# One table word for GpSimd's two counts, and wider address loads for TensorE, in a four-layer graph network

## The edit

GpSimd's two counts of a column are put into one word: `ring * 8192 + end`. VectorE makes these words with one operation over one row of the table, for which the row with `ring` is loaded a second time, to the partition on which `end` lies. GpSimd loads 16 such words at once and takes them apart with a shift and two masks. TensorE loads its two address rows 16 words at a time, every sixteenth step, and no longer 8 every eighth. A wait of VectorE for the table's store is replaced by its wait for the table's load.

```diff
-STEPW, VIRTW, BATCH = 8, 16, 4
+STEPW, VIRTW, BATCH = 16, 16, 4
+ENDS = 8192
...
+        ringrow = cmps[:, :, :].rearrange("p a b -> p (a b)")[32:33, 0:2 * VPAD].bitcast(I32)
...
-            sp.wait_ge(tab_loaded, 16 * 9)
+            sp.wait_ge(cmp_used, 3 * CG + VC)
+            sp.dma_start(ringrow, virt_rows.rearrange("(q c) p -> q (c p)", q=3)[1:2, :]).then_inc(tab_loaded, 16)
+            sp.wait_ge(tab_loaded, 16 * 10)
...
-            pool.wait_ge(tab_loaded, 16 * 9)
+            pool.wait_ge(tab_loaded, 16 * 10)
+            pool.wait_ge(mark_made, 1)
...
             def mark(k, j, it):
                 if j == 0:
-                    held["end"], held["ring"] = words(32, k + 1, BSTEPS), words(64, k, NEV + EPRE)
-                pool.wait_ge(events_done, held["ring"][j] & 255)
-                pool.wait_ge(step_done, held["end"][j] & 8191)
+                    held["mark"] = words(32, k + 1, (NEV + EPRE + 1) * ENDS)
+                pool.wait_ge(events_done, held["mark"][j] >> 13 & 255)
+                pool.wait_ge(step_done, held["mark"][j] & (ENDS - 1))
                 pool.sem_inc(column_done, 1)
...
-            act.wait_ge(tab_loaded, 16 * 9)
+            act.wait_ge(tab_loaded, 16 * 10)
...
-            pe.wait_ge(tab_loaded, 16 * 9)
+            pe.wait_ge(tab_loaded, 16 * 10)
...
+            v.wait_ge(tab_loaded, 16 * 10)
+            both_(out=virttab[32:33, 1:VPAD], in0=ringrow[:, 0:VPAD - 1], scalar=float(ENDS), in1=virttab[32:33, 1:VPAD],
+                  op0=ALU.mult, op1=ALU.add).then_inc(mark_made, 1)
+            v.wait_ge(mark_made, 1)
             v.wait_ge(key_copied, 10)
-            v.wait_ge(tab_stored, 48)
```

## What the kernel has to compute

```python
edge_index = jnp.stack([src, dst])           # 206,250 edges sorted by dst, 6,250 nodes, 64 features
h = relu(layernorm(x)); x = x + attention_over_edges(h, edge_index)        # layer 0
h = relu(layernorm(x)); x = x + graph_convolution(h, src, dst)             # layer 1
h = relu(layernorm(x)); x = x + edge_mlp_messages(h, edge_attr, src, dst)  # layer 2
h = relu(layernorm(x)); x = x + gated_graph(h, src, dst, edge_type)        # layer 3, four steps
# layers 1 and 3 need, of every edge type: sum over edges of h[src], per dst
agg = jax.ops.segment_sum(h[src], dst, num_segments=n)
```

## Baseline

| | |
|---|---|
| time, median of 3 (lowest, highest) | 16,587.61 us (16,586.49, 16,602.9) |
| profiled execution: time, span | 16,586.16 us, 16,584.4 us |
| granted TensorE clock over the span | 0.792 |
| span / busy PE, DVE, ACT, POOL | 71%, 40%, 21%, 38% |
| matmuls of `count` (L1081) | 4,859, the last near 4,220 us |
| chain that ended last: POOLq L749 | 10% of the span |
| 390 to 4,050 us: busy PE, DVE, ACT, POOL | 1,680, 2,453, 1,285, 0 us |

### Its profile

How to read it: one execution, slowest core, us unless ns; L and a number is a source line. 1 busy time by engine, 2 the same in 40 slices (tenths; PEclk the granted TensorE clock), 3 DMA queues, 4 the chain that set the end, 5 groups by cost and what they waited for, 6 DMA issues and landing times.

```text
span 16584.4 us, 311796 instructions
## 1 busy us (share of the span) xinstructions
PE 11817.6 (71%) x67022; PEld 7551.9 (46%) x67023; DVE 6555.0 (40%) x30913; ACT 3439.7 (21%) x9727; POOL 6294.5 (38%) x6084
## 2 busy tenths in 40 slices
PE   2444444444688886877677676777668999999999
PEld 2222222222577775455555555555546444444443
DVE  6666666666444445233333333333332000000000
ACT  1333333333111111022222222222221000000000
POOL 2000000000477775188888888888860000000000
PEclk8555555555555555899999999999987999999999
DMA  2222222222222222633333333333354989989898
GB/s 93 79 85 81 82 84 84 78 86 89 64 50 51 50 50 53 222 42 41 41 41 42 41 41 41 42 41 41 41 39 174 345 322 348 341 331 342 330 343 306
DMA packets 1177918, 2115.01 MB, mean 128 GB/s; under 512 B 404316, under 2 KB 1020527, under 8 KB 1076671
## 3 DMA queue, kind: packets, MB, share of 16 engines
q1 hardware_dynamic: 828198, 1822.92, 31.4%
q0 software_dynamic: 348960, 284.02, 12.9%
HBM read 1647.55 MB, written 458.86 MB: 127 GB/s over the span
## 4 chain that ended last, share of the span: by engine, by line
PE 33%; POOL 25%; issue 22%; POOLq 11%; DVE 5%; DMA 2%; ACT 1%; DVEq 1%; SPq 0%; ACTq 0%
POOL G L466 18%; PE ps L1365 13%; POOLq L749 10%; PE ps L1370 7%; POOL reverse L781 6%; PE ps L1081 5%; DMA reverse<-SD,sidx 2%; DVE hots L1685 1%; PE ps L1307 1%; DVE hots L1684 1%; DVE hots L1683 1%; POOL scatter_hold L780 1%; PE ps L1168 1%; ACT stagebuf L810 1%; PE ps L410 0%
## 5 line engine op out<-in xcount | busy, mean ns | idle before, releaser
L1081 PE MATMUL ps<-hots 128*128 128x392 f16 x4859 | 1778.6, 477 | 2112.7 <-ACT stagebuf L810 800.7
L781 POOL DMA_INDIRECT reverse<-SD,sidx x1660 | 2650.9, 1597 | 389.9 <-issue 378.7
L1365 PE MATMUL ps<-chunk,feat 128*128 128x512 f16 (+1 forms) x10192 | 2279.0, 375 | 14.4 <-DVE feat L2000 13.4
L1081 PEld LDWEIGHTS ps<-hots 128*128 128x128 f16 x4859 | 677.3, 139 | 2974.9 <-issue 2915.9
L810 ACT ACTIVATE stagebuf<-ps 128x392 f32 x3248 | 1376.8, 522 | 2546.0 <-POOLq L762 2543.9
L466 POOL DMA_INDIRECT G<-kv_table,idx x1660 | 1676.6, 1010 | 493.9 <-issue 493.6
L466 POOL DMA_INDIRECT G<-h_table,idx x1660 | 1652.5, 995 | 493.6 <-issue 488.8
L464 POOL TENSOR_TENSOR hold_out<-hold_in 128x1 f32<-128x1 f32 x166 | 79.3, 478 | 4435.9 <-DMA idx<-index_table 4434.5
L1854 DVE TENSOR_TENSOR acc<-acc,ps 128x132 f32 x1660 | 484.7, 292 | 3123.5 <-PE ps L1231 3106.1
L1683 DVE TENSOR_SCALAR hots<-count_lo,key_lo 128x128 f16<-128x128 f16 x4859 | 1196.8, 246 | 1291.6 <-PE ps L1084 1290.4
L1228 PE MATMUL ps<-MS,OH 128*128 128x128 f32 x3320 | 779.1, 318 | 1282.3 <-ACT SD L872 1276.5
(11 more groups left out here) (392 smaller groups left out, 17874.6 us busy)
## 6 DMA issues: line engine op xcount, KB each, us to landing
chunk<-adj SPq DMA_DIRECT2D x720, 1792.0 KB, 9.0
adj<-stagebuf SPq DMA_DIRECT2D x406, 784.0 KB, 5.2
chunk<-adj SPq DMA_DIRECT2D x60, 1232.0 KB, 7.4
G<-in_edge SPq DMA_DIRECT2D x1660, 32.0 KB
G<-kv_table,idx POOLq DMA_INDIRECT x1660, 2.5
G<-h_table,idx POOLq DMA_INDIRECT x1660, 2.5
reverse<-SD,sidx POOLq DMA_INDIRECT x1660
reverse<-acc SPq DMA_DIRECT2D x4, 3225.0 KB, 20.0
```

The lines of the kernel that those rows point to most:

```text
L781: nc.gpsimd.indirect_dma_start(reverse[j % R], bass.IndirectOffsetOnAxis(sidx[:, j:j + 1], 0), SD[:, j % R, :], None, compute_op=ALU.add). ...
L1081: nc.tensor.matmul(ps[:, bass.ds(held["to"][j % STEPW], 2 * COMBS)], hots[:, j % BRING, 0:P], hots[:, j % BRING, P:P + 2 * COMBS], start=F ...
L1365: nc.tensor.matmul(bank[k % 2][:, 0:cols], feat[0][:, hi, 0:2, :].rearrange("p a d -> p (a d)"), columns(chunk4, i % DRING, m, cols), star ...
```

## Expected

In the building stage VectorE sets the floor, but GpSimd's table loads lie on the chain. 16,588 - 274 + 30 = about 16,340 us; TensorE stopping less often behind a full ring makes it 16,320 us, range 16,150 to 16,450 us.

## Measured

The edit hardly moved the run time (+0.27%).

The changed kernel takes 16,633.32 us (median of 16 runs, 16,611.47 to 16,640.0) against 16,586.48 us of the kernel before (16 runs): ratio 1.0027, 95% interval 1.002 to 1.0035. It is slower by 47 us. The profiled execution has a span of 16,630.1 us at a granted clock of 0.796.

A forecast was written before the change was run, and what follows sets the result against it.

The forecast's parts named there:

- GpSimd's part: Building stage, GpSimd's table loads: dropping the 1.24 us load of each pair saves 203 x 1.35 = 274 us.
- The extra register operation: GpSimd, one per column: costs 32 ns, hides behind ScalarE's copies except at a round's ends; 10 to 20 us back.
- TensorE's part: TensorE's wider address loads: 75 us back against perhaps 60 us gained, called level.
- The growth of a load: TensorE's two remaining address loads: each grows by 0.25 us, estimated from ScalarE's 16-word load at 1.02 us.
- Both terms: TensorE's address loads: longer loads give 75 us back, half of 304 rounds on the path; removed loads gain perhaps 60 us.
- the removed loads: TensorE, two loads in sixteen steps: they stood where it mostly waited for VectorE anyway; perhaps 60 us gained.
- The sentence on the other side: TensorE's one long stall outlasts the ring's eight one-hots, 1 us in each of 304 rounds: 16,650 us; slower, chance 0.04.

## Review

### Why the prediction was wrong

The prediction said 16,320 us, faster with a chance of 0.91; the kernel takes 16,633 us and is slower by 47 us. Point by point:

**GpSimd's part was right.** The claim was that of each pair of loads the cheap one of 1.24 us goes and the one of 7 us stays, 203 times, for a net gain of 244 to 264 us. In the changed kernel the load that is left has a median of 7.06 us, and all loads of GpSimd together take 1,423 us where they took 1,705 us. With this part alone the kernel took 16,328 us, 258 us less than before. The extra register operation (35 ns per column) was not timed alone; a gain of 258 us leaves no room for more of it than was forecast.

**TensorE's part was called level, and that step failed.** The wider address loads were taken to cost about 75 us and to give 60 us back. Put on top of GpSimd's part they cost 305 us (16,328 to 16,633 us), and that is why the change is slower in all. Two things were wrong in the step. In what follows a round is sixteen steps, numbered 0 to 15; TensorE waits at steps 0, 4, 8 and 12 for the next four one-hots (VectorE makes one for each step, in a ring of eight buffers) and for a free bank (one of the eight that it adds into and ScalarE empties), and loads its addresses before step 0 and, where the loads are 8 wide, again before step 8.

The first is the two sizes. The growth of a load was taken from ScalarE's load at 0.25 us. The three loads ahead of a round lasted 1.17, 0.59 and 0.76 us (medians by place) and now 1.17, 1.11 and 1.28 us: 0.52 us for eight more words, twice as much. From first to last they take 3.89 us for 2.86 us, or 6.75 us for 5.01 us in the 145 of 304 rounds in which a GpSimd load is under way. Summed over the stage, the pause before step 0 grew by 485 us (forecast: 75) over the kernel with GpSimd's part alone, and the time at step 8 fell by 413 us (forecast: 60). Both terms were several times too small, and it is luck that they nearly cancel: 72 us are left. As far as the loads themselves go, "level" was not far off.

The second is the main cause, and it was left out of the sum: **without the pause before step 8, TensorE takes sixteen one-hots in a row, and only eight can lie ready.** The forecast said that the removed loads stood where TensorE mostly waited for VectorE anyway. The traces say otherwise. With GpSimd's part alone the last one-hot needed at step 8 had been ready for at least 1.3 us in 302 of 303 rounds: TensorE waited there for its loads, and VectorE used that time to get ahead. TensorE takes a step in 0.35 us and VectorE needs 0.53 us to make one. At the start of every round after the first all eight one-hots are ready, in the kernel before and in the changed one alike, so the pause before step 0 was already long enough to fill the ring, and its growth (from 3.5 to 4.9 us, medians from matmul to matmul) only makes VectorE stand longer (2.31 us in one such pause of the changed kernel). The difference comes in the middle of the round: at step 8 six one-hots are ready with the second pause, and only the four that are needed without it (medians). In the changed kernel TensorE starts 299 of 303 times at step 8, and 246 of 303 times at step 12, 0.22 to 0.24 us behind the end of the one-hot that it needs: 71 + 193 = 264 us of waiting (the steps' own 0.35 us taken off). With GpSimd's part alone one start of all these had so short a distance.

The 305 us are then: 264 us of waiting for one-hots; 114 us more of waiting for a free bank at step 12, in 53 rounds (187 us and now 301 us); nothing more from the loads at steps 0 and 8, whose 72 us are the wait for one-hots at step 8; and some 70 us back in the other steps. The wait adds to the time in full, because TensorE and not VectorE is the slower of the two over a round: with GpSimd's part alone the medians of TensorE's sixteen steps add up to about 10.2 us, and VectorE makes sixteen one-hots in 8.4 us.

**The profile's own view hides it.** The table of waits puts 105 us to VectorE's one-hots and 1,017 us to ScalarE's copies in the changed kernel, since it names what ended last before a start, and in a burst ScalarE ends a copy every 0.4 us. With GpSimd's part alone it errs the other way: it puts 655 us to the one-hots, although at step 8, where TensorE stood in every round, the needed one had been ready for 1.3 us and more and the loads ended later. That this is how the view comes to its sums is a reading of the trace. The fixed distance of 0.23 us behind the one-hot is what tells the cases apart.

**What shows that it is the ring.** With sixteen one-hot buffers and nothing else the changed kernel took 16,264 us, 370 us less, with loads as long as before; no start at step 8 or 12 stood at 0.23 us any more, and VectorE's idle time fell from 1,361 to 974 us. The same sixteen buffers with loads 8 wide gave nothing (16,334 us beside 16,328 us), so it is not the longer loop of VectorE either, which comes with the deeper ring in both. A ring of eight was enough for two bursts of eight and not for one of sixteen. Two parts of the 370 us are not explained by it: about 100 us at step 0, whose cause is open, and 18 us in the twelve steps without a wait, which go with the higher granted clock. The wait for a bank at step 12 did not go with the deeper ring (314 us).

A slower clock is no rival: TensorE's granted clock, 1,000 to 3,000 us, was 0.56 with GpSimd's part alone, 0.60 in the changed kernel and 0.64 with sixteen buffers.

**The sentence on the other side was nearly the case.** It named TensorE's long pause outlasting the eight one-hots, at 1 us in each of 304 rounds, and 16,650 us. Measured: 305 us / 304 = 1.0 us a round, and 16,633 us. It had the ring and the price; that the price fits so well is in part luck, since 264 us are the wait for one-hots and the rest is a sum of other gains and losses, and the pause outlasted the ring before the change as well. Its chance, 0.04, was far too low. A row of the profile before could have raised it: VectorE waits 1,267 us for TensorE in 536 pieces, so its ring already ran full in the pauses, and there was no stock beyond eight for a longer burst.

**What stays open.** In the kernel before, with GpSimd's two loads left in, TensorE's wider loads cost 137 us and not 305 us (16,723 us). The wait for one-hots is the same there, 67 + 192 = 259 us. The difference lies at steps 0, 4 and 8, which by the sums over the stage cost 48, 63 and 52 us less than on top of GpSimd's part. That the longer rounds of GpSimd hide part of the longer pause is likely, since nearly half of the pauses fall into a GpSimd load, but it was only argued: no run changes the overlap alone.

### What to carry to other kernels

An engine that pauses to load registers is fed by a ring, and its pauses are also the time in which the feeder catches up. So before pauses are merged for fewer and wider loads, compare the burst that comes of it with what lies ready and what the feeder adds meanwhile. Here a burst of sixteen steps at 0.35 us asks for its last four one-hots 12 x 0.35 = 4.2 us after its start, and by then a feeder at 0.53 us has made less than the eight that are missing from a ring of eight. Where the ring is short, deepen it in the same change, or leave the pauses spread; sixteen buffers were enough here, and no depth between was run. A pause in which the fed engine waits for its own loads is not idle time that is hidden anyway: look how long the buffer that it needs next had been ready. And when two edits come in one change, time each alone: here one was worth -258 us and the other, on top of it, +305 us.

### What the runs showed of the hardware

- GpSimd's first load of 16 words behind its loop's branch took 7.15 us (median of 203, kernel before), and an equal load right behind it 1.24 us. With the second gone the first still took 7.05 us. ScalarE's load of 16 words, which is also the first behind a loop's branch, took 1.02 us, and TensorE's first, of 4 words, 1.17 us, so the branch alone does not make it 7 us. What the 7 us are spent on, no run here shows. The Trainium skill, "Runtime: NRT & Kernel Launch", section "Instruction fetch mechanics", says that a taken branch whose target lies outside the current window of two pages of instructions must wait until the target's page is fetched; whether that is it here, no run shows.
- A word costs about 65 ns on TensorE (0.52 us for eight more) and at most 78 ns on GpSimd (1.24 us for sixteen). The same section of the Trainium skill gives about 200 ns for a register, even in bulk. The traces here do not agree, and the measurement decides.
- TensorE's three loads take 5.01 us instead of 2.86 us (medians, loads 8 wide) when a GpSimd load of 7 us is under way. GpSimd's load is not slowed in turn: in the changed kernel it took 7.05 us in the 145 cases in which it overlapped loads of TensorE and 7.06 us in the 58 others. What the two share, no run shows.
- TensorE's step took 0.35 us where the granted clock was at its lower level (1.2 GHz) and 0.19 to 0.23 us where it was at the higher one (2.4 GHz), medians. With sixteen buffers and loads 16 wide 545 of the steps between waits began at the higher level, with loads 8 wide 331, which goes with the 69 us between the twelve steps of the two.
